# Sending the last four experts' rows to one of two sums in memory in a mixture-of-experts block

### What is the reference?

```python
h = _layernorm(x, axis=-1) * (1 + cb) + sb        # x: after the second attention
xe = xpad[buf]                                     # (64, 128, 256): the rows of each expert
h = silu(einsum('ecd,eid->eci', xe, w1)) * einsum('ecd,eid->eci', xe, w3)
ye = einsum('eci,edi->ecd', h, w2)
op = ye[fe, pc] * keep[:, None]
routed = (op * gate_vals.reshape(-1)[:, None]).reshape(N, TOPK, D).sum(axis=1)
x = x + gb * (routed + z)
```

### What was edited?

Experts 60 to 63 all add to sum 1, so that sum 0 gets 30 experts (its last one is 58) and sum 1 gets 34. `SUM_OF` says which sum an expert adds to and `PLACE_IN_SUM` how many adds to that sum come before it; the waits of GpSimd, ScalarE and SyncE use them. The two sums swap their buffers: sum 0 is read into `zall`, whose columns no gathered row uses, and sum 1 into `accs`. VectorE adds sum 0 first, as before.

```diff
--- before.py
+++ after.py
@@ -27,6 +27,9 @@
 OUT_TILES = NT // OUT_PARTS
 RING = 8
 ROWS, LAG = 8, 2
+LASTS = 4
+SUM_OF = [e % 2 if e < E - LASTS else 1 for e in range(E)]
+PLACE_IN_SUM = [SUM_OF[:e].count(SUM_OF[e]) for e in range(E)]
 LN_EPS, RMS_EPS, HYP_EPS, MAX_NORM = 1e-5, 1e-6, 1e-7, 0.99
 L1_SCALE = float((128 + DR) ** -0.5)
 MOD_ROWS = ((0, 2), (0, 5), (1, 2), (1, 5))
@@ -416,8 +419,8 @@
                     sp.wait_ge(s_y, (r - 1) * RING + (u + 1))
                     sp.dma_start(ring[:, u, :], a["we"][r * RING + u]).then_inc(s_ew[u], 16)
                     sp.dma_start(ring2[0:I2, u, :], a["we2"][r * RING + u]).then_inc(s_ew[u], 16)
-            for u, dst in enumerate((accs, zall)):
-                sp.wait_ge(s_add[u], 16 * (E // 2))
+            for u, dst in enumerate((zall, accs)):
+                sp.wait_ge(s_add[u], 16 * SUM_OF.count(u))
                 for c in range(OUT_PARTS):
                     w = slice(c * OUT_TILES, (c + 1) * OUT_TILES)
                     sp.dma_start(dst[:, w, :], accd[u][w.start * P:w.stop * P, :].rearrange("(t p) m -> p t m", p=P))\
@@ -1019,7 +1022,7 @@
             def scaled(e):
                 act.wait_ge(s_y, e + 1)
                 if e >= ROWS:
-                    act.wait_ge(s_add[e % 2], 16 * ((e - ROWS) // 2 + 1))
+                    act.wait_ge(s_add[SUM_OF[e - ROWS]], 16 * (PLACE_IN_SUM[e - ROWS] + 1))
                 af(ys[:, e % ROWS, :], (OTp, mis)[e % 2][:, 0:M], ACT.Copy, scale=slots[:, 1, e:e + 1]).then_inc(s_ys, 1)
 
             def shared(kind, b, j):
@@ -1347,14 +1350,14 @@
                 w = slice(c * OUT_TILES, (c + 1) * OUT_TILES)
                 gate = gm[:, 3, w.start // TT, :].unsqueeze(1).to_broadcast([P, OUT_TILES, M])
                 v.wait_ge(s_ew[c], 32 * (E // RING) + 16)
-                link(ve.tensor_tensor(accs[:, w, :], accs[:, w, :], gate, ALU.mult))
-                link(ve.tensor_tensor(X[:, w, :], X[:, w, :], accs[:, w, :], ALU.add))
+                link(ve.tensor_tensor(zall[:, w, :], zall[:, w, :], gate, ALU.mult))
+                link(ve.tensor_tensor(X[:, w, :], X[:, w, :], zall[:, w, :], ALU.add))
             for c in range(OUT_PARTS):
                 w = slice(c * OUT_TILES, (c + 1) * OUT_TILES)
                 gate = gm[:, 3, w.start // TT, :].unsqueeze(1).to_broadcast([P, OUT_TILES, M])
                 v.wait_ge(s_ew[1 * OUT_PARTS + c], 32 * (E // RING) + 16)
-                link(ve.tensor_tensor(zall[:, w, :], zall[:, w, :], gate, ALU.mult))
-                ve.tensor_tensor(X[:, w, :], X[:, w, :], zall[:, w, :], ALU.add).then_inc(s_fin, 1)
+                link(ve.tensor_tensor(accs[:, w, :], accs[:, w, :], gate, ALU.mult))
+                ve.tensor_tensor(X[:, w, :], X[:, w, :], accs[:, w, :], ALU.add).then_inc(s_fin, 1)
 
 
         @block.gpsimd
@@ -1464,9 +1467,9 @@
             def scatter(e):
                 pool.wait_ge(s_ys, e + 3)
                 if e >= 2:
-                    pool.wait_ge(s_add[e % 2], 16 * (e // 2))
-                gp.indirect_dma_start(accd[e % 2], bass.IndirectOffsetOnAxis(toku[:, e:e + 1], 0), ys[:, e % ROWS, :], None,
-                                      compute_op=ALU.add).then_inc(s_add[e % 2], 16)
+                    pool.wait_ge(s_add[SUM_OF[e]], 16 * PLACE_IN_SUM[e])
+                gp.indirect_dma_start(accd[SUM_OF[e]], bass.IndirectOffsetOnAxis(toku[:, e:e + 1], 0), ys[:, e % ROWS, :], None,
+                                      compute_op=ALU.add).then_inc(s_add[SUM_OF[e]], 16)
 
             for e in range(ROWS):
                 gather(e)
```

### What does the profiler show before the change?

How to read it: one execution, slowest core, us unless ns; L and a number is a source line. 1 busy time by engine, 2 the same in 40 slices (tenths; PEclk the granted TensorE clock), 3 DMA queues, 4 the chain that set the end, 5 groups by cost and what they waited for, 6 DMA issues and landing times.

```text
span 2142.5 us, 27141 instructions
## 1 busy us (share of the span) xinstructions
PE 1981.7 (92%) x9498; PEld 1248.6 (58%) x9498; DVE 1036.6 (48%) x2595; ACT 924.4 (43%) x2180; POOL 958.5 (45%) x777
## 2 busy tenths in 40 slices
PE   7899999999999999999999898899999998689994
PEld 4555555555565555556555455555555555668883
DVE  4343335434343543434455655555555555844445
ACT  3443434344344444434455445445454544423331
POOL 1434344453524435363434344434544340667772
PEclk9999999999999999999999999999999998999997
DMA  6300001000000000000000000000000000358996
GB/s 236 118 1 1 23 0 28 0 23 1 22 1 1 23 1 23 1 1 20 4 1 1 0 1 1 1 1 1 1 1 1 1 15 19 108 150 234 241 236 163
DMA packets 51059, 91.21 MB, mean 43 GB/s; under 512 B 9968, under 2 KB 36592, under 8 KB 50416
## 3 DMA queue, kind: packets, MB, share of 16 engines
q1 hardware_dynamic: 38640, 72.72, 10.2%
q0 software_dynamic: 12288, 16.79, 4.3%
HBM read 72.32 MB, written 17.17 MB: 42 GB/s over the span
## 4 chain that ended last, share of the span: by engine, by line
PE 83%; DVE 10%; ACT 4%; issue 2%; DMA 1%; DVEq 0%; SPq 0%; ACTq 0%
PE sco L539 22%; PE ps L643 11%; PE ps L629 11%; PE ps L666 7%; PE ps L647 6%; PE ps L523 6%; PE sco L768 4%; PE ps L525 3%; PE sco L786 2%; PE ps L655 1%; PE ps L775 1%; PE ps L776 1%; DVE rtv L1077 1%; PE ps L562 1%; DVE Ss L1077 1%
## 5 line engine op out<-in xcount | busy, mean ns | idle before, releaser
L1384 POOL TENSOR_TENSOR rtv<-big,att 128x512 f32<-128x512 f32 (+1 forms) x135 | 171.4, 1270 | 814.0 <-ACT big L831 810.3
L629 PEld LDWEIGHTS ps<-ident,big 128*128 128x128 f32 x2304 | 274.1, 141 | 192.8 <-issue 143.8
L629 PE MATMUL ps<-ident,big 128*128 128x128 f32 x2304 | 327.4, 275 | 23.3 <-ACT big L825 7.2
L825 ACT ACTIVATE big<-rtv,nmax 128x128 f32<-128x128 f32 (+7 forms) x256 | 198.1, 774 | 304.4 <-DVE nmax L1077 304.1
L1187 DVE COPY PTs<-ps 128x512 f32<-128x512 f32 x216 | 148.7, 688 | 353.5 <-PE ps L629 353.1
L643 PE MATMUL ps<-PTs,vbig 128*128 128x512 f32 x576 | 296.2, 596 | 9.7 <-DVE PTs L1187 8.7
L539 PE MATMUL sco<-hT,big 128*128 128x512 f32 (+3 forms) x768 | 295.5, 503 | 0.4 <-DVE nmax L1077 0.2
L825 ACT ACTIVATE big<-Ss,nmax 128x128 f32<-128x128 f32 (+7 forms) x256 | 197.8, 773 | 139.2 <-DVE nmax L1077 138.3
L1077 DVE CUSTOM_DVE_ANT_0 rtv<-sco,rtv 128x128 f32<-128x128 f32 (+7 forms) x256 | 193.1, 754 | 122.3 <-PE sco L539 118.2
L1077 DVE CUSTOM_DVE_ANT_0 Ss<-sco,rtv 128x128 f32<-128x128 f32 (+7 forms) x256 | 192.1, 750 | 75.5 <-PE sco L539 62.5
L666 PE MATMUL ps<-att,OTs 128*128 128x256 f32 x768 | 189.2, 382 | 14.1 <-DVE OTs L1192 12.0
(11 more groups left out here) (231 smaller groups left out, 2755.0 us busy)
## 6 DMA issues: line engine op xcount, KB each, us to landing
att<-in_we SPq DMA_DIRECT2D x64, 496.0 KB, 4.0
att<-in_wq SPq DMA_DIRECT2D x8, 640.0 KB, 4.0
routed_sum<-rinvw SPq DMA_DIRECT2D x2, 2176.0 KB, 11.9
att<-in_wo SPq DMA_DIRECT2D x8, 512.0 KB, 4.9
vbig<-routed_sum SPq DMA_DIRECT2D x8, 512.0 KB, 8.0
att<-in_we SPq DMA_DIRECT2D x64, 48.0 KB, 4.5
X<-in_x SPq DMA_DIRECT2D x2, 1024.0 KB, 14.9
att<-in_rope SPq DMA_DIRECT2D x2, 1024.0 KB, 7.0
```

The source lines that it names most:

```text
L629: last_ = tr(ptp[c % 2][:, h * P:(h + 1) * P], Pr[:, i % 2, h, j * P:(j + 1) * P], ident[:])
L825: af(Pr[:, i % 2, j, 0:(i + 1) * P], Ss[c % 2][:, 0:(i + 1) * P], ACT.Exp, scale=-1.0, bias=nmax[:, c % 2:c % 2 + 1], accum_out=rsum[:, i ...
L1384: gp.tensor_tensor(r[lo:P, 0, :], q[lo:P], rope[lo:P, 0, w], ALU.mult).then_inc(s["ropem"], 1)
```

### How fast was the old version?

| what | value |
|---|---|
| time, median of 3 runs | 2144.69 us (2143.48 to 2145.35) |
| the profiled execution's own time | 2144.34 us |
| its span | 2142.5 us |
| TensorE busy (matmul) | 1981.7 us, 92% |
| VectorE busy | 1036.6 us, 48% |
| ScalarE busy | 924.4 us, 43% |
| GpSimd busy | 958.5 us, 45% |
| mean granted TensorE clock | 0.983 |

### What did the forecast say?

Bound by the tail's serial adds: from 2104.52, four 4.3 us steps, 3.8 landing and 2.5 disturbance reach 2128.0; 4.05 read and 13.0 to the end give 2145.1, 2.6 later. Forecast time 2147.3 us, range 2143.5 to 2152.0.

### What happened to the run time?

The kernel needs nearly the same time, 0.16% more.

| | before | after |
|---|---|---|
| time, median of 17 runs each | 2145.86 us | 2149.95 us (2145.54 to 2151.97) |
| ratio of the times, 95% interval | | 1.0016 (1.0010 to 1.0023) |
| span of the profiled execution | 2142.5 us | 2147.2 us |
| its mean granted TensorE clock | 0.983 | 0.982 |

What follows compares the result with a forecast made beforehand.

Steps and rivals of the forecast that it cites:

- the collision with the read: First sum's 2 MB read collides with the adds of 59 and 60; with VectorE's operations beside later issues, 2.5 us more.
- the wake: GpSimd's time from one add's landing to issuing the next add to the same sum, taken as 0.5 us.
- The adds of 59 to 63 become a serial chain, which eats more than the gain.: Tail: all five go to sum 1, each waiting for the one before; end 2.6 us later despite 10.1 us taken off.
- One link costs 4.3 us: Chain on sum 1: four steps of 4.3 us and one landing of 3.8 us from 2104.52 give 2125.5.
- From the issue of 59 to the last landing: Chain on sum 1: from 2104.52, steps, landing and 2.5 us of disturbance make the sum complete near 2128.0.
- Behind the last add nothing changes: After sum 1 is complete: 4.05 us for its read and 13.0 us to the end, as before.
- 10.1 us of VectorE's work leave the path: Tail: the first half of VectorE's sixteen operations moves out, starting right behind its part of expert 63; 10.1 us.
- Even without any disturbance the sum is only 2142.6: End of the span without the 2.5 us of disturbance: 2142.6 us, so a clear gain is hardly possible.
- The strongest way to slower: Read holds the adds of 59 and 60 until through: 6.5 us twice, 4.5 us per add after; time about 2150.5 us.

### Why was the prediction nearly right, and which term was too small?

The kernel became 0.16% slower (2149.95 against 2145.86 us, ratio 1.0016, interval 1.0010 to 1.0023) because the last adds to memory now run one after the other. The change takes away VectorE's wait of 7.8 us for the first sum and puts one of 12.9 us for the second in its place. Taken apart by experiments, on the stretch from VectorE's last operation on expert 63 to the end (31.2 us before, 36.3 after): starting VectorE early gives back 7.7 us (23.5 us in a kernel without the chain and with a quarter of the early read, whose output lacks the rows of experts 60 and 62 and most of the first sum); the serial chain costs 9.5 us (33.0 with it, 23.5 without, both with a small early read; 9.1 with the full read, 36.3 against 27.2); the collision of the early read with the adds costs 3.3 us (36.3 against 33.0). -7.7 + 9.5 + 3.3 = 5.1 us; that they add up to 36.3 - 31.2 is so by construction, and each comes from one profiled execution of a kernel. The timed runs (ratios 0.9967, 1.0007 and 1.0016) give -7.1, +8.6 and +1.9 us for the same three steps, 3.4 us in all. They show the gain and the cost of the chain clearly, but not the collision by itself: the intervals with the small read (0.9998 to 1.0017) and with the full one (1.0010 to 1.0023) overlap. That the read delays an add rests on the landing times below.

The forecast was 2147.3 us, with most of the chance on a change within 0.2%; it came out so, for the reason given in it. One term of its sum, the collision with the read, was clearly too small, and another, the wake, a little.

Point by point:

- **The adds of 59 to 63 become a serial chain, which eats more than the gain.** Right, and it is the main cause of the loss. With the last four adds spread over sum 1 and a third, unread sum, and the early read kept, the kernel took 0.9983 of the time before instead of 1.0016. With only expert 62 moved, two links less, it came out level (1.0000, interval 0.9991 to 1.0009).
- **One link costs 4.3 us, 3.8 for the landing and 0.5 for GpSimd's wake.** The landing was right: with the read of the first sum held back, five adds landed after 3.70 to 3.85 us each. The wake was too small, 0.73 us from landing to issue; the 0.7 us read from an add that had been disturbed was the normal value and should not have been rounded down. With it the undisturbed chain took 21.8 us and not 21.0, 0.8 us more.
- **The read of the first sum collides with the adds of 59 and 60, and with VectorE's operations makes 2.5 us.** This is the term that was mis-sized: it was 3.9 us, the chain's 25.7 us against 21.8 with the read held back. And its form was another. The read was to start near 2103.7 us and started at 2106.38, because the add of 58 was issued at 2101.73 and not at 2099.89. So 59, issued 1.9 us ahead of the read, landed untouched after 3.8 us, and all that the read cost fell on 60 (6.96 us). That 59 was spared was luck of the moment at which the read began: where 60 and 62 went to a third sum, and all adds before them were the same, the read began 1.3 us ahead of 59, and 59 took 7.48 and 60 6.7 us. With VectorE held back until the second sum was there, 60 still took 7.02 us, so the read costs 3.3 us of it; VectorE's share, 0.6 us, is the add of 61, whose instruction took 2.24 instead of 1.55 us beside VectorE. With the first sum's read cut to a quarter the kernel was at 1.0007 of the time before (0.9998 to 1.0017).
- **From the issue of 59 to the last landing**, the sum of these steps, the forecast had 23.5 us (2128.0 - 2104.5) and the profile 25.7: 0.8 us of wakes and 1.4 us of collision were missing. That is why the span ended at 2147.2 and not at the forecast 2145.1 us. The forecast time, 2147.3 us, counted +2.6 us from 2144.69; the measured medians differ by 4.1 us.
- **Behind the last add nothing changes: 4.05 us for the read, 13.0 us to the end.** Right: 3.99 and 13.0 us.
- **10.1 us of VectorE's work leave the path.** Right as an account of the new path, but it is not what could have been won. VectorE does all sixteen operations behind its part of expert 63 in any case, about 20 us. What an early start can save is only its idle time, 7.8 us; with no chain and hardly a collision the gain was 7.7 us and VectorE then ran without a pause. The ceiling could have been read from the trace: the first operation on the sum waited 7.82 us.
- **"Even without any disturbance the sum is only 2142.6, so a clear gain is hardly possible."** Borne out: with most of the read's collision gone and the chain kept the kernel was still not faster than before.
- **The strongest way to slower**, the read holding two adds and 6.5 us for each, did not come in the profiled execution: it held one.

The Trainium skill (DMA: Bandwidth & Descriptors, Queues, rings and completion order) says that each DMA engine takes turns between the queues that have work, a packet at a time, and that such a packet is typically some 9 to 17 descriptors, at most 64. Here the add of 60 got no turn for over 2 us: with nothing else moving, the first data of such an add are seen 2.1 us after its issue, which for the one issued at 2109.00 would be 2111.1, but none of the 699 rows of about 1 KB that were moved from 2111 to 2113 us belong to its queue, and it landed at 2115.96. Those 699 are 44 for each of the 16 engines. If a row of 1 KB is one of the page's descriptors, an estimate from its figures is a wait of at most 0.8 us for a packet of 17 and of 2.9 us for one of 64; so the trace fits the largest packets of the page and not the typical ones. The first row of the add is seen only after 2113.4 us. Whether the engines' turns or the fetching of the add's descriptors held it wasn't told apart.

### What carries over to other kernels?

Before work is moved to another accumulator so that the first one is free early, count the links: adds that must land before the next may start cost landing plus wake each (here 3.8 + 0.7 us), while adds to two sums overlap and follow the pace of the producer (2.4 us). What an earlier start of an engine can win is that engine's idle time in the tail, and not the length of the work that is moved forward. And a large read that is started early shares the DMA engines with whatever small transfers the chain consists of. Holding it back until they are through is no remedy by itself: here that saved 3.9 us in the chain, left VectorE idle for 19.6 us (7.8 before the change) and made the kernel slower still (1.0061 of the time before).

### What did the runs show of the hardware that was not expected?

- A read of 2 MB in four transfers on one queue delayed adds of 128 rows of 1 KB that were issued behind it on another queue. Alone such an add lands after 3.8 us. Issued 1.2 to 1.3 us behind the start of the read it landed after 7.02 and 7.48 us, 2.6 us behind after 6.96, 3.7 us behind after 6.7 and 4.0 us behind after 5.59 us. Issued 1.3 us ahead of the read it took 4.58 us, and 1.9 us ahead 3.8 us.
- GpSimd needed 0.73 us from the landing of an add to the issue of the next wherever it had waited for that landing, against 0.3 us from the end of a ScalarE operation.
- The issue of an indirect add takes GpSimd 1.55 to 1.63 us, and up to 2.24 us in several cases beside VectorE's operations with two inputs, on 128x1024 elements and, earlier in the expert stage, on 128x512; other issues beside the same operations took 1.55 to 1.57 us. With VectorE held back all five of the chain took 1.55 us. The Trainium skill (SBUF — State Buffer, SBUF: two separate sides) says that a VectorE instruction with two inputs in SBUF and a GpSimd instruction that reads SBUF block each other, the later one until the first has ended. The traces agree in that every issue above 1.63 us lay beside such an operation, and was longer by 0.1 to 0.7 us; they do not show why some were spared.
